# A graph attention layer in three stages: full-depth bias and head-selector matmuls, two pairs of score banks, separate output row buffers

### What does this kernel compute?

```python
h = jnp.maximum(_layernorm(x), 0.0)
xp = (h @ W).reshape(n, H, HD)
a_src = jnp.einsum('nhd,hd->nh', xp, att_src)
a_dst = jnp.einsum('nhd,hd->nh', xp, att_dst)
e = jax.nn.leaky_relu(a_src[src] + a_dst[dst], 0.2)     # edges and self loops
m = jax.ops.segment_max(e, dst, num_segments=n)
ex = jnp.exp(e - m[dst])
denom = jax.ops.segment_sum(ex, dst, num_segments=n)
alpha = ex / (denom[dst] + 1e-16)
out = jax.ops.segment_sum(alpha[:, :, None] * xp[src], dst, num_segments=n)
r = out.reshape(n, D) + bias + h
hn = (r - mean(r)) / jnp.sqrt(var(r) + 1e-05) * ln_g + ln_b
x + relu(hn @ W1 + b1) @ W2 + b2
```

### What was edited?

The bias and ones operands and the head selectors are 128 rows deep in place of 2 and 16; the rows that were not there are zero in one operand at least. The score banks are two pairs, used in turn. The filler matmuls of the second stage, six before, are eight and write the bank of the row sum, of which there is one in place of two. The first stage keeps the projected rows and the state rows in a buffer each, whole in each partition, and GpSimd copies the 256 features from the first into the second.

```diff
@@ -111,13 +111,13 @@
         inverse = sb("inverse", [P, 1])
         ones_col = sb("ones_col", [P, 1], BF16)
         power_col = sb("power_col", [P, 1], BF16)
-        pick = sb("pick", [A2, H, P], F32R)
+        pick = sb("pick", [P, H, P], F32R)
         wx = [sb(f"wx{k}", [P, KC, DX], F32R) for k in range(2)]
         w1p = [sb(f"w1p{k}", [P, KC, D], F32R) for k in range(2)]
         w2p = [sb(f"w2p{k}", [P, KC, D], F32R) for k in range(2)]
-        b1_rows = sb("b1_rows", [2, D], F32R)
-        bias_rows = sb("bias_rows", [2, D], F32R)
-        ones_rows = sb("ones_rows", [2, CH], F32R)
+        b1_rows = sb("b1_rows", [P, D], F32R)
+        bias_rows = sb("bias_rows", [P, D], F32R)
+        ones_rows = sb("ones_rows", [P, CH], F32R)
         b2b = sb("b2b", [P, D])
         spare = sb("spare", [P, 1])
 
@@ -142,13 +142,13 @@
             wad = sb("wad", [P, KC, 2, H], F32, st)
             gcol = sb("gcol", [P, KC], F32, st)
             lbcol = sb("lbcol", [P, KC], F32, st)
-            row_f = sb("row_f", [2, 2, D], F32, st)
-            row_high = sb("row_high", [2, 2, D], F32R, st)
-            row_low = sb("row_low", [2, 2, D], F32, st)
-            row_part = sb("row_part", [2, 2, D], F32, st)
-            ones_f = sb("ones_f", [2, CH], F32, st)
+            row_f = sb("row_f", [P, 2, D], F32, st)
+            row_high = sb("row_high", [P, 2, D], F32R, st)
+            row_low = sb("row_low", [P, 2, D], F32, st)
+            row_part = sb("row_part", [P, 2, D], F32, st)
+            ones_f = sb("ones_f", [P, CH], F32, st)
             zero = sb("zero", [P, 2, DS], F32, st)
-            pickf = sb("pickf", [A2, H, P], F32, st)
+            pickf = sb("pickf", [P, H, P], F32, st)
             poweri = sb("poweri", [P, 2], I32, st)
             s_in = sb("s_in", [P, C], I32, st)
             d_in = sb("d_in", [P, C], I32, st)
@@ -168,7 +168,7 @@
             def _(sp):
                 by_row = "(c p) n -> p c n"
                 for k, v in enumerate((bias, b1)):
-                    sp.dma_start(row_f[:, k], v.rearrange("(a n) -> a n", a=1).broadcast_to([2, D])).then_inc(loaded, 16)
+                    sp.dma_start(row_f[:, k], v.rearrange("(a n) -> a n", a=1).broadcast_to([P, D])).then_inc(loaded, 16)
                 sp.dma_start(wf[:], w.rearrange(by_row, p=P)).then_inc(loaded, 16)
                 sp.dma_start(w1f[:], w1.rearrange(by_row, p=P)).then_inc(loaded, 16)
                 sp.dma_start(w2f[:], w2.rearrange(by_row, p=P)).then_inc(loaded, 16)
@@ -242,15 +242,15 @@
                 for parts, whole_w in ((wx, wxf), (w1p, w1g), (w2p, w2f)):
                     nc.vector.tensor_tensor(parts[1][:], whole_w[:], parts[0][:].bitcast(F32), ALU.subtract)
                 dve.wait_ge(turned0, 1)
-                nc.vector.tensor_tensor(row_f[:, 1], pb[0:2, 0, 0:D], row_f[:, 1], ALU.add).then_inc(folded, 1)
+                nc.vector.tensor_tensor(row_f[:, 1], pb[:, 0, 0:D], row_f[:, 1], ALU.add).then_inc(folded, 1)
                 dve.wait_ge(folded, 6)
                 nc.vector.tensor_copy(row_high[:], row_f[:]).then_inc(folded, 1)
                 dve.wait_ge(folded, 7)
                 nc.vector.tensor_tensor(row_low[:], row_f[:], row_high[:].bitcast(F32), ALU.subtract)
-                nc.vector.tensor_scalar(row_part[:], row_high[:].bitcast(F32), ident[0:2, 0:1], None, ALU.mult).then_inc(folded, 1)
+                nc.vector.tensor_scalar(row_part[:], row_high[:].bitcast(F32), ident[:, 0:1], None, ALU.mult).then_inc(folded, 1)
                 dve.wait_ge(folded, 8)
                 for k, rows_of in enumerate((bias_rows, b1_rows)):
-                    nc.vector.scalar_tensor_tensor(rows_of[:], row_low[:, k], ident[0:2, 1:2], row_part[:, k], ALU.mult, ALU.add)
+                    nc.vector.scalar_tensor_tensor(rows_of[:], row_low[:, k], ident[:, 1:2], row_part[:, k], ALU.mult, ALU.add)
 
             @block.scalar
             def _(act):
@@ -262,7 +262,7 @@
             def _(pe):
                 pe.wait_ge(loaded, 16 * 12)
                 for c in range(KC):
-                    ins = nc.tensor.matmul(pb[0:2, 0, 0:D], lbcol[:, c:c + 1].broadcast_to([P, 2]), w1f[:, c],
+                    ins = nc.tensor.matmul(pb[:, 0, 0:D], lbcol[:, c:c + 1].broadcast_to([P, P]), w1f[:, c],
                                            start=(c == 0), stop=(c == KC - 1))
                 ins.then_inc(turned0, 1)
 
@@ -278,7 +278,8 @@
             norm = sb("norm", [P, 2, 2, Q], F32, st)
             hs = sb("hs", [P, 2, Q, D], F32, st)
             hT = [sb(f"hT{k}", [P, 2, KC, CH], F32R, st) for k in range(2)]
-            ev = sb("ev", [P, 4, Q, RW], F32, st)
+            ev = sb("ev", [P, 4, Q, DX], F32, st)
+            es = sb("es", [P, 4, Q, DS], F32, st)
             self_raw = sb("self_raw", [P, 2, Q, H], F32, st)
             dnear = sb("dnear", [P, 6], F32, st)
             mk = sb("mk", [P, 2, 3, 4, P], BF16, st)
@@ -305,6 +306,7 @@
             hT_low = sem("hT_low", st)
             times_w = sem("times_w", st)
             evicted = sem("evicted", st)
+            copied = sem("copied", st)
             self_scored = sem("self_scored", st)
             one_set = sem("one_set", st)
             near_ready = sem("near_ready", st)
@@ -336,11 +338,12 @@
                     if o.live:
                         k = o.slot(4)
                         sp.wait_ge(self_scored, 2 * (o.n + 1))
+                        sp.wait_ge(copied, o.n + 1)
                         if not o.looped and o.n == NC - 1:
 
                             sp.wait_ge(rows_out[(k - 1) % 4], 32 * ((o.n - 1) // 4 + 1))
-                        sp.dma_start(rows(xp_rows, o, 0, DX), ev[:, k, :, 0:DX]).then_inc(rows_out[k], 16)
-                        sp.dma_start(rows(state_rows, o, 0, DS), ev[:, k, :, A2:RW]).then_inc(rows_out[k], 16)
+                        sp.dma_start(rows(xp_rows, o, 0, DX), ev[:, k]).then_inc(rows_out[k], 16)
+                        sp.dma_start(rows(state_rows, o, 0, DS), es[:, k]).then_inc(rows_out[k], 16)
                 pipeline(sp, step, NC, DEPTH, 8)
                 for k in range(4):
                     sp.wait_ge(rows_out[k], 32 * (NC // 4))
@@ -349,7 +352,7 @@
 
             @block.vector
             def _(dve):
-                nc.vector.memset(ev[:, :, :, DX:DX + H], 1.0).then_inc(one_set, 1)
+                nc.vector.memset(es[:, :, :, D:D + H], 1.0).then_inc(one_set, 1)
 
                 def step(at):
                     f, n1, a, s = at(1), at(2), at(4), at(7)
@@ -388,7 +391,7 @@
                         dve.wait_ge(evicted, Q * (s.n + 1))
                         nc.vector.tensor_tensor(self_raw[:, j], ev[:, k, :, 0:H], ev[:, k, :, H:A2], ALU.add).then_inc(self_scored, 1)
                         dve.wait_ge(self_scored, 2 * s.n + 1)
-                        nc.vector.scalar_tensor_tensor(ev[:, k, :, DX + H:RW], self_raw[:, j], SLOPE, self_raw[:, j], ALU.mult, ALU.max).then_inc(self_scored, 1)
+                        nc.vector.scalar_tensor_tensor(es[:, k, :, D + H:DS], self_raw[:, j], SLOPE, self_raw[:, j], ALU.mult, ALU.max).then_inc(self_scored, 1)
                     for l in range(3):
                         g1 = at(2 + l)
                         if g1.live and g1.slot(4) == 0:
@@ -440,7 +443,7 @@
             @block.gpsimd
             def _(pool):
                 def step(at):
-                    f, c = at(2), at(3)
+                    f, c, e = at(2), at(3), at(7)
                     if f.live:
                         j = f.slot(2)
                         pool.wait_ge(normed, 2 * (f.n + 1))
@@ -458,6 +461,11 @@
                         pool.wait_ge(shifted1, c.n + 1)
                         own_wait(pool)
                         pool.tensor_copy(norms[:, bass.ds(c.n, 1)].rearrange("p a k q -> p (a k q)"), norm[:, c.slot(2)].rearrange("p k q -> p (k q)")).then_inc(kept_norms, 1)
+                    if e.live:
+                        k = e.slot(4)
+                        pool.wait_ge(evicted, Q * (e.n + 1))
+                        own_wait(pool)
+                        pool.tensor_copy(es[:, k, :, 0:D], ev[:, k, :, A2:DX]).then_inc(copied, 1)
                 pipeline(pool, step, NC, DEPTH, 8)
 
             @block.scalar
@@ -472,7 +480,7 @@
                             act.wait_ge(rows_out[k], 8 * (e.n - k))
                         for q in range(Q):
                             act.wait_ge(times_w, Q * e.n + q + 1)
-                            ins = nc.scalar.activation(ev[:, k, q, 0:DX], p1[:, q, 0:DX], ACT.Copy)
+                            ins = nc.scalar.activation(ev[:, k, q], p1[:, q, 0:DX], ACT.Copy)
                             ins.then_inc(evicted, 1)
                     if a.live:
                         j = a.slot(2)
@@ -544,7 +552,7 @@
             raw = sb("raw", [P, 4, H], F32, st)
             score = sb("score", [P, 16, H], F32, st)
             score_parts = sb("score_parts", [P, 4, A2], F32R, st)
-            sT = sb("sT", [A2, 2, 512], F32R, st)
```

(39 more changed lines are left out.)

### What does the profiler show before the change?

The page is one execution under the profiler, slowest core; times in us unless marked ns, Lnnn a source line. Parts: engine busy times, 40 slices in busy tenths (PEclk is TensorE's granted clock), DMA queues, the critical chain, the costliest instruction groups (busy, mean ns, idle before and its releaser), DMA issues. The chain is left out here.

```text
span 4540.2 us, 84519 instructions
## 1 busy us (share of the span) xinstructions
PE 4063.1 (89%) x21652; PEld 2990.2 (66%) x21748; DVE 2651.5 (58%) x8372; ACT 2375.8 (52%) x5441; POOL 2259.1 (50%) x2471
## 2 busy tenths in 40 slices
PE   7999999999777777777777777759999999999999
PEld 5888888888644444444444444437777777777777
DVE  6666666666434444444444444447777777777776
ACT  5777777777511111111111111148888888888885
POOL 2222222222244444444444444367778777787774
PEclk9999999999967788877778788879999999999999
DMA  6888888888712222221222222145555555565553
GB/s 204 288 289 285 287 287 286 287 288 286 248 50 58 62 59 63 63 58 54 58 59 59 63 63 59 47 155 203 205 205 208 206 205 203 204 208 206 203 205 117
DMA packets 446113, 753.80 MB, mean 166 GB/s; under 512 B 36762, under 2 KB 339228, under 8 KB 445980
## 3 DMA queue, kind: packets, MB, share of 16 engines
q1 hardware_dynamic: 411484, 669.69, 43.7%
q0 software_dynamic: 34496, 82.74, 6.5%
HBM read 384.33 MB, written 367.97 MB: 166 GB/s over the span
## 5 line engine op out<-in xcount | busy, mean ns | idle before, releaser
L517 PE MATMUL p<-wx,hT 128*128 128x272 f32 x4704 | 798.4, 306 | 0.0
L517 PEld LDWEIGHTS p<-wx,hT 128*128 128x128 f32 x4704 | 629.9, 189 | 75.6 <-issue 0.2
L1087 PE MATMUL p<-nT,w1p 128*128 128x512 f32 x2352 | 637.4, 407 | 3.1 <-DVE uT L951 3.1
L1075 PE MATMUL p<-w2p,uT 128*128 128x256 f32 x4704 | 599.4, 284 | 0.9 <-DVE y L981 0.9
L638 POOL DMA_INDIRECT state_rows<-new,taken_r x196 | 197.8, 1009 | 772.6 <-DVE weight L833 453.1
L691 ACT ACTIVATE stt<-pS 128x8 f32<-128x8 f32 x196 | 34.7, 177 | 1044.5 <-DVE stt L794 1036.5
L1075 PEld LDWEIGHTS p<-w2p,uT 128*128 128x128 f32 x4704 | 564.7, 189 | 1.5 <-issue 1.5
L456 POOL TENSOR_TENSOR norm<-ven,half 128x4 f32<-128x4 f32 x196 | 202.5, 1033 | 718.8 <-issue 712.1
L1004 POOL TENSOR_TENSOR r<-hs_,msg 128x1024 f32<-128x1024 f32 x196 | 468.7, 2391 | 118.6 <-issue 75.5
L1087 PEld LDWEIGHTS p<-nT,w1p 128*128 128x128 f32 x2352 | 415.2, 189 | 123.4 <-issue 51.9
L951 DVE SCALAR_TENSOR_TENSOR uT<-p,uT 128x512 fp32r<-128x512 f32 x392 | 270.8, 691 | 355.6 <-ACT uT L1034 355.6
(11 more groups left out here) (147 smaller groups left out, 7541.9 us busy)
## 6 DMA issues: line engine op xcount, KB each, us to landing
xp_rows<-ev SPq DMA_DIRECT2D x196, 544.0 KB, 3.4
state_rows<-ev SPq DMA_DIRECT2D x196, 544.0 KB, 4.8
xs<-in_x SPq DMA_DIRECT2D x196, 512.0 KB, 5.3
xs_<-in_x SPq DMA_DIRECT2D x196, 512.0 KB, 3.4
msg<-state_rows SPq DMA_DIRECT2D x196, 512.0 KB, 5.1
out<-y SPq DMA_DIRECT2D x196, 512.0 KB, 3.2
mask_rows<-mk SPq DMA_DIRECT2D x49, 384.0 KB, 2.4
mks<-mask_rows SPq DMA_DIRECT2D x49, 384.0 KB, 3.4
```

Source lines behind the costliest of these rows:

```text
L517: nc.tensor.matmul(p1[:, q, 0:DX], hT[d][:, j, c, q * P:(q + 1) * P], wx[e][:, c], start=(n == 0 and c == 0), stop=False)
L1075: ins = nc.tensor.matmul(p3[:, q // 2, (q % 2) * D:(q % 2 + 1) * D], uT[d][:, j, c, q * P:(q + 1) * P], w2p[e][:, c], start=(n == 0 and c ...
L1087: nc.tensor.matmul(p2[:, o_], w1p[e][:, c, o_ * P:(o_ + 1) * P], nT[d][:, j, c], start=(n == 0 and c == 0), stop=False)
```

### What were the times without the change?

| | |
|---|---|
| median of 3 runs | 4542.84 us (4500.58 to 4560.39) |
| profiled execution | 4542.05 us, span 4540.2 us |
| granted TensorE clock, mean | 0.915 of full speed |
| TensorE matmul busy | 4063.1 us (89%) |
| VectorE busy | 2651.5 us (58%) |
| ScalarE busy | 2375.8 us (52%) |
| GpSimd busy | 2259.1 us (50%) |

### What was expected?

It took TensorE to set the pace in each stage, with the DMA engines limiting the first stage's gain. Savings of 175 + 205 + 150 = 530 us off 4543 gave 4015 us, range 3860 to 4220.

### Did it help?

The kernel now needs 18.2% less time.

The changed kernel takes 3707.53 us (median of 4 runs, 3705.57 to 3715.95) against 4533.83 us (median of 4) for the kernel before: a ratio of 0.8184 with a 95% interval of 0.8126 to 0.8242, 826 us less.

What follows compares the result with a forecast made beforehand.

Steps and rivals of the forecast that it cites:

- the direction: Whole kernel: faster by over 2%, chance 0.94; within 2%, 0.04; slower, 0.02.
- one stage: Third stage: 150 us saved at its 392 bias matmuls.
- two terms: First stage, 175 us saved; second stage, about 205 us saved over 196 steps.
- the bias matmul's surplus is 0.39 us a group: First stage: a weight load that can't hide where the row count changes costs 0.39 us, 306 us over 784 groups.
- Third stage: 392 bias matmuls, 150 us: Third stage: the same 0.39 us surplus goes at 392 bias matmuls, 150 us; GpSimd and ScalarE, at 80%, allow it.
- First stage: the DMA engines leave only 14%, 175 us: First stage: DMA engines at share 0.86 reach their limit first, so 175 us are counted of the 306 us surplus.
- GpSimd has room for the copy: First stage: GpSimd, busy 232 of 1000 us, can take on the copy.
- Second stage: the closed wait gives 1.3 us a step, the selectors 0.3, the fillers cost 0.7, 205 us in all: Second stage: these three net 0.9 to 1.2 us saved a step, about 205 us for 196 steps.
- Selectors, 0.3 us a step: Second stage: full-depth selector matmuls take some 0.3 us off each step.
- The closed wait: Second stage: a second pair of score banks removes TensorE's wait for the maximum before the mask matmul, 1.3 us a step.
- Two more fillers cost 0.7 us a step: Second stage: two added filler matmuls, each some 0.35 us apart, cost 0.7 us a step.

### Why the prediction missed: the direction and one stage right, two terms too small

The main cause of the measured outcome is the depth of the small matmuls. Where a matmul over 2 or 16 rows stands between matmuls over 128 rows, the weight load of the short one and that of the one behind it start only with their own matmul, and not while the matmul ahead runs. That costs about 0.2 us on the way down and 0.2 us on the way up again (a group of six matmuls and its bias took 1.27 us with 2 rows and 0.87 us with 128). With the bias alone put back to 2 rows, the first stage took 1229.4 us and the third 1549.6 us, what they took before the change (1229.7 and 1549.2), and the kernel 4142.99 us in place of 3707.53. In the second stage, full-depth selectors alone, with one pair of banks and six fillers as before, reached 1360.5 us, as the whole change did (1360.7), from 1761.3.

Point by point:

- *TensorE sets the pace in each stage, and the bias matmul's surplus is 0.39 us a group.* Right. The first group after the transposes of a tile gains less (1.24 to 0.96), so 784 groups gave 287.5 and not 306 us. A bias of 64 rows in the third stage cost like one of 2 rows (1546.9 against 1549.2 us), and one of 127 rows in the first stage cost nothing (941.9 against 942.2 us). The Trainium skill, *TensorEngine Tiling (Array Packing)*, section Tiling Modes, says that the array can be cut into tiles of 64 or 32 rows and that changing the mode drains TensorE. The two depths fit that; that a short matmul here is such a change of mode, no run shows.
- *Third stage: 392 bias matmuls, 150 us.* Right: 148.4 us. ScalarE and GpSimd, at 80% of it before, did not get in the way.
- *First stage: the DMA engines leave only 14%, 175 us.* This is the first step that failed. The 14% of idle DMA time in the kernel before amount to a ceiling of 287 / 0.86 = 334 GB/s, for the short pieces that the kernel before stored. With each row padded so that pieces stay at 1,088 bytes, the engines moved 350 GB/s, TensorE was idle for 23 of 750 us, and the stage gained 217 us; with pieces of 4,352 bytes they moved 379 GB/s, TensorE was busy without a break, and the stage gained 287.5. The diff made the pieces four times as long, and the prediction counted that as nothing. The Trainium skill, *DMA: Bandwidth & Descriptors*, section Specifications, gives about 358 GB/s as the HBM limit of one core, half of the 716 GB/s of a stack. The 379 GB/s of this stage, reads and writes together and with one core at work, stand above that half, and the measurement decides.
- *GpSimd has room for the copy.* Right: a copy takes 1.04 us a tile, and TensorE was busy without a break.
- *Second stage: the closed wait gives 1.3 us a step, the selectors 0.3, the fillers cost 0.7, 205 us in all.* This is the second step that failed, and in kind; by itself it takes the time out of the range. The clock was left out. The kernel before ran this stage at a granted clock of 0.81, that is partly at the 1.2 GHz level. Its 64 steps at 2.4 GHz throughout took 7.13 us from state update to state update, and the mean of all 194 was 8.71 us. As an estimate from these two, the full clock alone is worth 1.58 x 196 = 310 us of the 400.6.
- *Selectors, 0.3 us a step.* No row stood behind this term, and it is the one that was furthest off: full-depth selectors alone gave 401 us, 2.0 us a step. At the full clock they shorten a step by 0.55 us, from 7.13 to 6.58 us, as much as the four matmuls that fill a pair of score banks gained (1.47 to 0.92 us). The rest came with the clock: with one pair of banks and its wait of 1.8 us in each step still there, it was 0.98.
- *The closed wait.* It did close, but it added nothing to the selectors: 1360.5 us without the second pair and with it. With 16-row selectors it gave 373 us, at a clock of 0.90 and not at the full one: TensorE may be slow in some steps when it no longer ends each step, and there the state update waited for the gathered rows in 96 of 168 steps. The floor with two pairs is the loop of scatter, gather and state update, 6.3 us. In the kernel after, the state update waits for the gathered rows in 109 of 171 steps. With the selectors alone TensorE still ended 118 of 172 steps, in 6.58 us at a clock of 0.98. That both came to the same stage time is in part luck: with both changes a step at the full clock took 6.37 us, but the clock was 0.92.
- *Two more fillers cost 0.7 us a step.* They cost 55 us in all (0.28 us a step) with one pair and full-depth selectors, 93 us with one pair and 16-row selectors (a comparison that also has the one row-sum bank in it), and nothing measurable with two pairs. With full-depth selectors they lifted the clock by 0.01 or 0.02, which paid for nothing.

What keeps the clock up in the second stage, the 0.5 us that TensorE no longer loses between selectors or the deeper use of the array itself, was not told apart. With two pairs of banks and six fillers the clock was 0.90 with 16-row and with 128-row selectors alike.

### What carries over to other kernels?

In a dense TensorE loop of 128-row matmuls, pad a short one with zero rows to the full 128. Here a bias over 2 or 64 rows cost about 0.4 us more than one over 128, and 127 rows cost nothing more; nothing between 64 and 127 was tried. When a diff speeds an engine up, take the next limit from the kernel as it will be, with its new piece lengths, and not from the share that the old one shows. Where the granted clock is below 1.00, price the clock first, and expect two changes that each cure the same limit to add up to one of them; run them apart before keeping both. Here the second pair of banks and the two fillers could have been left out.

### What did the runs show of the hardware that was not expected?

- The depth matters by a step and not in proportion: a bias over 2 and over 64 rows cost alike, and so did one over 127 and over 128; selector matmuls over 16 and over 64 rows both stood 0.31 and 0.42 us apart at the full clock.
- A DMA share can read above 1: 1.04 at 350 GB/s with short pieces. Share and GB/s of a stage with slack gave a ceiling 5% too low (334 against 350).
- Idle gaps of 1.7 us in each step, with one pair of banks and full-depth selectors, did not bring the clock down (0.99); the same gaps, with 16-row selectors and 0.5 us more lost between them, did (0.80).
- In the kernel after, the half clock came only around the transpose of every fourth step, where TensorE waited 2.2 us for the new scores: all 65 steps that had a part at the half clock are that step or the next.
